# A graph-diffusion kernel on eight cores: one strip of the second chunk turned on the chip, one strip of the own rows loaded transposed

**Profile.** The page is one execution under the profiler, slowest core; times in us unless marked ns, Lnnn a source line. Parts: engine busy times, 40 slices in busy tenths (PEclk is TensorE's granted clock), DMA queues, the critical chain, the costliest instruction groups (busy, mean ns, idle before and its releaser), DMA issues.

```text
span 432.3 us, 7411 instructions; the slowest of 8 cores (429.3 to 432.5 us)
## 1 busy us (share of the span) xinstructions
PE 415.2 (96%) x1906; PEld 323.6 (75%) x1906; DVE 358.7 (83%) x507; ACT 349.1 (81%) x438; POOL 0.9 (0%) x9
## 2 busy tenths in 40 slices
PE   1999999999999999999999899999999999999997
PEld 1545667778888878887777587787878888787796
DVE  1547647998999997999998899988998989899931
ACT  2566657789999988989888798779999889989821
POOL 0000000000000000000000000000000000000000
PEclk9999999999999999999999999999999999999999
DMA  7999999999999999999999999999999999999000
GB/s 196 326 338 338 316 332 337 345 304 332 342 339 309 330 332 342 321 340 330 345 311 338 340 289 325 326 311 345 329 340 319 346 326 340 305 340 333 29 2 25
DMA packets 36760, 130.92 MB, mean 303 GB/s; under 512 B 4336, under 2 KB 4848, under 8 KB 36720
## 3 DMA queue, kind: packets, MB, share of 16 engines
q1 hardware_dynamic: 36720, 130.45, 91.7%
HBM read 130.17 MB, written 0.26 MB: 302 GB/s over the span
## 4 chain that ended last, share of the span: by engine, by line
PE 73%; DMA 13%; DVE 6%; issue 4%; ACT 3%; DVEq 0%; ACTq 0%; SPq 0%
PE ps L931 18%; PE ps L925 17%; PE ps L926 17%; PE ps L918 10%; DMA raw<-adj_nat 9%; PE ps L901 7%; DMA raw<-adj_t 3%; PE ps L946 2%; DVE s_lo L835 2%; DVE lo_slot L835 1%; DMA x<-x_in 1%; PE ps L858 1%; ACT hi L705 1%; DVE s_lo L795 1%; DVE own L829 1%
## 5 line engine op out<-in xcount | busy, mean ns | idle before, releaser
L705 ACT ACTIVATE hi<-raw 128x1024 fp32r<-128x1024 f32 x194 | 199.9, 1052 | 42.1 <-DMA raw<-adj_nat 22.1
L925 PE MATMUL ps<-hi,s_hi 128*128 128x512 f32 x240 | 97.8, 408 | 0.0
L926 PE MATMUL ps<-hi,s_lo 128*128 128x512 f32 x240 | 93.7, 390 | 0.0
L925 PE MATMUL ps<-hi,node_hi 128*128 128x512 f32 x214 | 89.1, 416 | 0.0
L835 DVE TENSOR_TENSOR lo_slot<-raw,hi 128x1024 fp32r<-128x1024 f32 x66 | 80.4, 1219 | 6.5 <-ACT hi L705 5.2
L926 PE MATMUL ps<-hi,node_lo 128*128 128x512 f32 x214 | 83.5, 390 | 0.0
L835 DVE TENSOR_TENSOR more_lo<-raw,hi 128x1024 fp32r<-128x1024 f32 x57 | 68.9, 1217 | 10.5 <-ACT hi L705 7.5
L925 PEld LDWEIGHTS ps<-hi,s_hi 128*128 128x128 f32 x240 | 45.1, 188 | 10.9 <-issue 2.0
L926 PEld LDWEIGHTS ps<-hi,s_lo 128*128 128x128 f32 x240 | 45.1, 188 | 10.4 <-issue 1.6
L835 DVE TENSOR_TENSOR s_lo<-raw,hi 128x1024 fp32r<-128x1024 f32 x36 | 43.9, 1220 | 6.2 <-ACT hi L705 4.6
L925 PEld LDWEIGHTS ps<-hi,node_hi 128*128 128x128 f32 x214 | 40.2, 188 | 10.6 <-issue 2.9
(11 more groups left out here) (75 smaller groups left out, 470.4 us busy)
## 6 DMA issues: line engine op xcount, KB each, us to landing
raw<-adj_nat SPq DMA_DIRECT2D x128, 512.0 KB, 11.9
raw<-adj_t SPq DMA_DIRECT2D x94, 512.0 KB, 14.3
more_raw<-adj_t SPq DMA_DIRECT2D x18, 512.0 KB, 14.5
own<-own_t SPq DMA_DIRECT2D x4, 512.0 KB, 13.4
x<-x_in SPq DMA_DIRECT2D x3, 512.0 KB, 11.8
x<-x_in SPq DMA_DIRECT2D x2, 256.0 KB, 6.4
out<-x SPq DMA_DIRECT2D x2, 128.0 KB, 1.7
w_sb<-w_in SPq DMA_DIRECT2D x1, 64.0 KB, 10.1
```

The costliest lines, as they stand in the source:

```text
L705: nc.scalar.activation(hi_of(u), source(u), ACT.Copy).then_inc(hi_done, 1)
L925: nc.tensor.matmul(ps[:, bank, :], still_hi[:, tile, :], moving, start=first, stop=False)
L926: nc.tensor.matmul(ps[:, bank, :], still_lo[:, tile, :], moving, start=False, stop=False)
```

**Old kernel.**

- median of 3 runs: 433.61 us (433.56 to 435.19)
- the profiled execution's own time, its span: 434.76 us, 432.3 us
- spans of the eight cores: 429.3 to 432.5 us
- TensorE, VectorE, ScalarE busy: 96%, 83%, 81% of the span
- DMA read from HBM: 130.17 MB
- 512 KB loads: adj_nat, adj_t, own_t, x_in: 128, 112, 4, 3 (and 2 of 256 KB)
- chain that ended last: TensorE 73%, DMA 13%, VectorE 6%, issue 4%, ScalarE 3%

**Computes.**

```python
h = relu(layernorm(x))                       # x: 4096 x 128
x_spec = adj.T @ h                           # adj: 4096 x 4096
x = x + adj @ (exp(-evals * t)[:, None] * x_spec)
h = relu(layernorm(x))
sens = exp(-(1 / adj - 1) ** 2 / (2 * 0.5 ** 2))
x = x + where(adj < 1, sens, 0) @ (h @ W + B)
```

**Change tried.** Segment two's order puts tiles 4 to 7 (chunk 1's rows) at places 1, 4, 7 and 9. Those four units are used for the spectrum as before and are also turned by TensorE through PSUM banks 2/3 and 0/1; ScalarE copies them to the last groups of `own`. They become chunk 1's groups 4 to 7, which are no longer loaded and are placed in segment three (three) and four (one). The own rows are turned in segments one and two only; their third strip (groups 8 to 11) now comes transposed from DRAM in four loads, issued in segment three. Own units stand early nine times instead of twelve (4, 3, 2), and three more between the first units of chunk 1. The loads of the last own strip are issued at units 126, 131, 136 and 141 instead of 118, 128, 138 and 146. The last unit of segment four is unit 140 instead of 139.

```diff
+FAR_CHUNK, FAR_STRIP = 1, 1
+FAR_TILES = range(BLOCK * FAR_CHUNK, BLOCK * (FAR_CHUNK + 1))
+FAR_GROUPS = range(GROUPS // STRIPS * FAR_STRIP, GROUPS // STRIPS * (FAR_STRIP + 1))
+FAR_PLACES = (1, 4, 7, 9)
+FAR_EARLY = [(2, 16), (2, 22), (2, 29), (3, 6)]
...
             if (f, at) in OWN_EARLY:
                 units.append((DIFFUSE, 0, OWN_EARLY.index((f, at))))
-    early = len(OWN_EARLY)
-    units += [(DIFFUSE, 1, g) for g in range(early)]
-    units += [(DIFFUSE, 0, g) for g in range(early, GROUPS)]
-    units += [(DIFFUSE, 1, g) for g in range(early, GROUPS)]
+            if (f, at) in FAR_EARLY:
+                units.append((DIFFUSE, FAR_CHUNK, FAR_GROUPS[FAR_EARLY.index((f, at))]))
+
+    known = GROUPS - GROUPS // STRIPS
+    later = iter(range(len(OWN_EARLY), known))
+    for g in range(known):
+        if g not in FAR_GROUPS:
+            units.append((DIFFUSE, 1, g))
+        if g in OWN_AMONG:
+            units.append((DIFFUSE, 0, next(later)))
+    units += [(DIFFUSE, 0, g) for g in range(known, GROUPS)]
+    units += [(DIFFUSE, 1, g) for g in range(known, GROUPS)]
     for m in range(2, CHUNKS):
...
 def tile_order(f):
 
-    order = list(range(TILES))
-    if f > 0:
-        order = order[BLOCK:]
-        for i in range(BLOCK):
-            order.insert(OWN_FROM + OWN_SPACE * i, i)
-    return order
+    if f == 0:
+        return list(range(TILES))
+    placed = {OWN_FROM + OWN_SPACE * i: i for i in range(BLOCK)}
+    if f == FAR_STRIP:
+        placed |= dict(zip(FAR_PLACES, FAR_TILES))
...
-OWN_EARLY = [(f, at) for f in (1, 2, 3) for at in (14, 18, 22, 26)]
-
+OWN_EARLY = [*((1, at) for at in (14, 18, 22, 26)), *((2, at) for at in (12, 19, 25)), *((3, at) for at in (14, 20))]
+
...
-TURNED_STRIPS = STRIPS - 1
-OWN_LOADS = {118: 12, 128: 13, 138: 14, 146: 15}
+TURNED_STRIPS = STRIPS - 2
+TURNED_GROUPS = TURNED_STRIPS * GROUPS // STRIPS
+LAST_STRIP = GROUPS - GROUPS // STRIPS
+OWN_LOADS = {70: 8, 80: 9, 90: 10, 100: 11, 126: 12, 131: 13, 136: 14, 141: 15}
...
+FAR = [AT[SPECTRUM, FAR_STRIP, i, FAR_STRIP] for i in FAR_TILES]
+FAR_LAG = 3
+FAR_BANKS = (2, 0, 2, 0)
+FAR_LAST = AT[DIFFUSE, FAR_CHUNK, FAR_GROUPS[-1]]
+
+KEEP_BANKS = ((2, 0, 6), (2,))
...
+def is_far(u):
+    return UNITS[u][0] == DIFFUSE and UNITS[u][1] == FAR_CHUNK and UNITS[u][2] in FAR_GROUPS
+
+
+LOADED = [u for u, unit in enumerate(UNITS) if unit[0] != MESSAGE and not is_own(u) and not is_far(u)]
 NTH_LOADED = {u: n for n, u in enumerate(LOADED)}
...
-                    if g == min(OWN_LOADS.values()):
-
-                        sp.wait_ge(unit_used, SEG_END[0] + 1)
-                        sp.wait_ge(h_ready, CHUNKS)
-                    sp.dma_start(own[:, g, :], own_t[g - TURNED_STRIPS * GROUPS // STRIPS]).then_inc(own_here, 16)
+                    if g == LAST_STRIP:
+
+
+                        sp.wait_ge(unit_used, FAR_LAST + 1)
+                    sp.dma_start(own[:, g, :], own_t[g - TURNED_GROUPS]).then_inc(own_here, 16)
...
-                if is_own(u):
+                if is_own(u) or is_far(u):
...
+                    if before in FAR:
+
+                        sp.wait_ge(far_turned, FAR.index(before) + 1)
...
+                for n in range(len(FAR)):
+                    if FAR[n] + FAR_LAG == u:
+                        act.wait_ge(far_turned, n + 1)
+
+                        act.wait_ge(unit_used, SEG_END[0] + 1)
+                        act.wait_ge(h_ready, CHUNKS)
+                        nc.scalar.activation(*far_place(n), ACT.Copy).then_inc(far_kept, 1)
...
+                    if u == CHUNK_START[0]:
+
+                        pe.wait_ge(far_kept, len(FAR))
...
+                if u in FAR:
+                    n = FAR.index(u)
+                    wait_source(pe, u)
+                    if n < 2:
+
+                        wait_kept(pe, len(KEEP_BANKS[0]))
+                    else:
+                        pe.wait_ge(far_kept, n - 1)
+                    for j in range(UNIT // P):
+                        last = nc.tensor.transpose(
+                            ps[:, FAR_BANKS[n] + j // BLOCK, j % BLOCK * P:(j % BLOCK + 1) * P],
+                            raw_of(u)[:, j * P:(j + 1) * P], ident[:, :])
+                    last.then_inc(far_turned, 1)
...
+                    if u > FAR[0]:
+
+                        pe.wait_ge(far_kept, min(sum(k < u for k in FAR), len(FAR)))
...
```

More of the change, by code:

```diff
@@ L75, in tile_order @@
 def tile_order(f):
-    order = list(range(TILES))
-    if f > 0:
-        order = order[BLOCK:]
-        for i in range(BLOCK):
-            order.insert(OWN_FROM + OWN_SPACE * i, i)
-    return order
+    if f == 0:
[3 more added lines that the diff above has]
+        placed |= dict(zip(FAR_PLACES, FAR_TILES))
+    others = iter(i for i in range(TILES) if i not in placed.values())
+    return [placed[at] if at in placed else next(others) for at in range(TILES)]
 OWN_FROM, OWN_SPACE = 10, 5
 TILE_ORDER = [tile_order(f) for f in range(len(SEGMENTS))]
-OWN_EARLY = [(f, at) for f in (1, 2, 3) for at in (14, 18, 22, 26)]
+OWN_EARLY = [*((1, at) for at in (14, 18, 22, 26)), *((2, at) for at in (12, 19, 25)), *((3, at) for at in (14, 20))]
+OWN_AMONG = (1, 2, 3)
 MESSAGES_IN = {3: 0, 4: 1, 5: 2, 6: 3}
@@ L95 @@
 H_END = SEG_END[-1]
+CHUNK_START = [min(AT[DIFFUSE, m, g] for g in range(GROUPS)) for m in range(CHUNKS)]
 CHUNK_END = [AT[DIFFUSE, m, GROUPS - 1] for m in range(CHUNKS)]
@@ L98 @@
 LAST = CHUNKS - 1
-TURNED_STRIPS = STRIPS - 1
-OWN_LOADS = {118: 12, 128: 13, 138: 14, 146: 15}
+TURNED_STRIPS = STRIPS - 2
+TURNED_GROUPS = TURNED_STRIPS * GROUPS // STRIPS
+LAST_STRIP = GROUPS - GROUPS // STRIPS
+OWN_LOADS = {70: 8, 80: 9, 90: 10, 100: 11, 126: 12, 131: 13, 136: 14, 141: 15}
 KEPT = [u for u, unit in enumerate(UNITS) if unit[0] == SPECTRUM and unit[2] < BLOCK and unit[3] < TURNED_STRIPS]
 KEPT_BY_DVE = (1,)
-KEEP_BANKS = ((2, 0, 6), (2,), (2,), (2,))
+FAR = [AT[SPECTRUM, FAR_STRIP, i, FAR_STRIP] for i in FAR_TILES]
[3 more added lines that the diff above has]
+KEEP_BANKS = ((2, 0, 6), (2,))
 END = len(UNITS)
@@ L144 @@
 LO_SWITCH = H_END + 3
-LOADED = [u for u, unit in enumerate(UNITS) if unit[0] != MESSAGE and not is_own(u)]
+def is_far(u):
+    return UNITS[u][0] == DIFFUSE and UNITS[u][1] == FAR_CHUNK and UNITS[u][2] in FAR_GROUPS
+LOADED = [u for u, unit in enumerate(UNITS) if unit[0] != MESSAGE and not is_own(u) and not is_far(u)]
 NTH_LOADED = {u: n for n, u in enumerate(LOADED)}
@@ L273, in build_program @@
     adj_t = nc.dram_tensor("adj_t", [LAST, GROUPS, P, UNIT], F32, kind="ExternalInput").ap()
-    own_t = nc.dram_tensor("own_t", [GROUPS // STRIPS, P, UNIT], F32, kind="ExternalInput").ap()
+    own_t = nc.dram_tensor("own_t", [GROUPS - TURNED_GROUPS, P, UNIT], F32, kind="ExternalInput").ap()
     x_in = nc.dram_tensor("x_in", [CHUNKS // 2, P, 2 * BLOCK, C], F32, kind="ExternalInput").ap()
@@ L341, in build_program @@
     own_turned = sem("own_turned")
+    far_turned = sem("far_turned")
+    far_kept = sem("far_kept")
     dve_kept = sem("dve_kept")
@@ L402, in build_program @@
     assert not WHOLE_TILES[-1]
+    far = own[:, -len(FAR_GROUPS):, :]
     def lo_of(u):
@@ L459, in source @@
             return own[:, PARTS * UNITS[u][1] + UNITS[u][2], :]
+        if is_far(u):
+            return far[:, UNITS[u][2] - FAR_GROUPS[0], :]
         return own[:, UNITS[u][2], :] if is_own(u) else raw_of(u)
@@ L464, in wait_own @@
         strip = g * STRIPS // GROUPS
-        if strip == TURNED_STRIPS:
-            eng.wait_ge(own_here, 16 * (g - TURNED_STRIPS * GROUPS // STRIPS + 1))
+        if strip >= TURNED_STRIPS:
+            eng.wait_ge(own_here, 16 * (g - TURNED_GROUPS + 1))
             return
@@ L488, in kept, with far_place @@
             ps[:, keep_bank(n):keep_bank(n) + PIECES, :].rearrange("p b (t n) -> p (b t) n", n=P)
+    def far_place(n):
+        return far.rearrange("p g (t n) -> p (g t) n", t=PIECES)[:, :, n * P:(n + 1) * P], \
+            ps[:, FAR_BANKS[n]:FAR_BANKS[n] + PIECES, :].rearrange("p b (t n) -> p (b t) n", n=P)
     def wait_source(eng, u):
@@ L496, in wait_source @@
             wait_own(eng, UNITS[u][2])
+        elif is_far(u):
+            eng.wait_ge(far_kept, len(FAR))
         else:
@@ L867, in pieces @@
                 tiles = [PIECES * b + i for i in range(PIECES)]
-                return [(a % 2, place(k, WHOLE_K), i, k == 0, k == TILES - 1) for i, k in enumerate(tiles)]
+                return [(a % 2, place(k, WHOLE_K), i, (u, i) == (CHUNK_START[a], 0), k == TILES - 1)
+                        for i, k in enumerate(tiles)]
             def unit(u):
@@ L996 @@
         in_maps.append({
-            "own_t": np.ascontiguousarray(own_turned[TURNED_STRIPS * GROUPS // STRIPS:]),
+            "own_t": np.ascontiguousarray(own_turned[TURNED_GROUPS:]),
             "adj_nat": np.ascontiguousarray(nat),
```

**Outcome.** The kernel now needs 1.2% more time.

| | before | after |
|---|---|---|
| median | 434.01 us (433.56 to 435.24, 5 runs) | 439.43 us (439.21 to 440.1, 5 runs) |
| ratio | 1 | 1.0117, 95% interval 1.0091 to 1.0143 |
| spans of the cores in the profiled execution | 429.3 to 432.5 us | 435.0 to 438.6 us |

A forecast was written before the change was run, and what follows sets the result against it. TensorE was taken to carry the chain from 84.8 us, with loads now binding at segment four's end: 2.5 us later, about 1 us more from the moved own load, 1.4 us back, about +2 us; 435.8 us, range 430.8 to 438.8.

The forecast's parts named there:

- The main cause: Before the end of segment four: four more loads come ahead of it, 6.3 us of transfer.
- the slack at the end of segment four: Segment four's last unit: lands at 221 us, segment ends at 228.6 against 233.6 us, about 4.3 us of slack.
- The load's pace: Segments two to four: a 512 KB load takes 1.58 us at 331 GB/s, carried over 86 loads from unit 44.
- From landing to last matmul: Segment four's last unit: landing to end takes at least about 3.3 us, two conversions and then matmuls.
- The four early turns: Segment two before position 10: four added turns are largely free, as each split unit leaves 0.22 us of slack.
- The turns taken away: Segment three: four turns removed, 3.5 us of TensorE work, all after unit 44 lands at 84.8 us.
- The strongest case for a gain: Whole kernel: if nothing else bound, the 3.5 us of removed turns would give about 430.1 us; faster had chance 0.22.
- What came back: Segment four's end: one more unit without a load stands there, already done, and gives back 1.4 us.

**Why the prediction was wrong.**

The forecast was 435.8 us, slower by 2.2 us, within 430.8 to 438.8 us; measured was 439.43 us, slower by 5.4 us.

**The main cause was named, and is shown.** A load brings a unit of 512 KB, and all engines go through the same list of units. The change keeps the total of bytes but pulls four loads (the third strip, 1024 columns, of the core's own rows) ahead of the end of segment four, the spectrum's last, and drops four of the second chunk that stood behind it. Up to unit 142, the last loaded one ahead of the spectrum turn (TensorE's transposes of the segment's result), there are 142 loads instead of 138. That unit landed at 234.4 instead of 228.4 us on core 0, and the turn started 7.0 us later. With the four loads of the last own strip issued behind segment four instead, the changed kernel took 433.92 us (ratio to before 1.0003, 0.9993 to 1.0012): the whole loss hangs on loads ahead of that point. With the third own strip loaded and nothing else changed, the old kernel took 440.94 us.

**The step that failed: the slack at the end of segment four.** The prediction let the segment's last unit land at 221 us, counted at least 3.3 us from there to its last matmul, and had that at 228.6 us: 4.3 us of slack, so that the segment would end only 2 to 2.5 us later for 6.3 us of added transfer. In the trace of core 0 that unit landed at 223.6 us before and its last matmul ended at 228.3 us, 4.7 us later; in the changed kernel, where the load sets the pace, the same took 4.3 us (229.5 to 233.7 us). So the slack was 0.4 us on core 0 and 1.0 us by the medians of the cores (5.2 and 4.3 us), and the segment ended 5.4 us later (228.3 to 233.7), not 2.5. Two terms were too small.

- The load's pace. The prediction took 1.58 us from the 331 GB/s of one window and carried it over 86 loads from unit 44. The landings give (228.4 - 84.8) / 89 = 1.61 us from unit 44 to unit 142 before, and (234.4 - 85.6) / 93 = 1.60 us after on core 0; by the medians of the cores it is 1.61 us in both. Three hundredths of a microsecond over 86 loads are 2.6 us, most of the slack. The Trainium skill (HBM Reference, Specifications (TRN2)) gives an effective share of about 358 GB/s per core with both cores of a pair streaming. The traces of the kernels before and after have 325 to 334 GB/s in the long loading stretches of core 0, with all eight cores streaming, and the measured rate is what counts here.
- From landing to last matmul: 4.3 us instead of 3.3. In the changed kernel segment four's last unit landed at 229.5 us. ScalarE first did an operation of the message weights (L749) and converted the unit behind it; VectorE's part and the last two matmuls followed (core 0 after, from the timelines of the three engines):

```profile
229.50 1.05 ACT L749 ACTIVATE work<-work 128x1024 f32<-128x1024 f32 x1
230.45 1.04 ACT L760 ACTIVATE hi<-raw 128x1024 fp32r<-128x1024 f32 x1
231.67 1.23 DVE L890 TENSOR_TENSOR lo_slot<-raw,hi 128x1024 fp32r<-128x1024 f32 x1 [0.68 <-ACT hi L760]
233.04 0.70 PE L990 MATMUL ps<-lo_slot,node_hi 128*128 128x512 f32 x2 [0.24 <-DVE lo_slot L890]
```

Unit 142 met the same on VectorE. In the old kernel, its way from the landing at 228.4 us to the turn's start at 232.5 us took 4.1 us, with a weights operation (L823) in front of its low part:

```profile
228.35 1.22 DVE L835 TENSOR_TENSOR s_lo<-raw,hi 128x1024 fp32r<-128x1024 f32 x1
229.49 1.22 DVE L823 SCALAR_TENSOR_TENSOR own<-own,work 128x1024 f32<-128x1024 f32 x1
230.62 1.22 DVE L835 TENSOR_TENSOR lo_slot<-raw,hi 128x1024 fp32r<-128x1024 f32 x1
```

Rows that were there to read would have said so directly. In the old kernel ScalarE waits for the DMA at 228.54 us for unit 142 and at 229.92 us for the next, so these loads were already consumed as they landed. The prediction read the chain of core 0, which names no load behind 85 us, and let TensorE's own work carry it to the end. The chains of the seven other cores do name one, landing at 237.2 to 239.7 us.

**The four early turns were not free.** They had been counted as largely hidden behind loads. The spectrum turn behind segment two started 3.1 us later on core 0 for 3.5 us of turns (before, then after):

```profile
127.33 1.03 PE L858 MATMUL ps<-ident,work 128*128 128x128 f32 x8
130.42 1.04 PE L913 MATMUL ps<-ident,work 128*128 128x128 f32 x8
```

With the third strip loaded and no early turns it started at 127.81 us. In the changed kernel this cost nothing at the end, because the loads set the pace again in segment four: with these turns the turn behind segment four started at 239.55 us, without them at 239.84 us.

**The turns taken away gave nothing.** With the DMA engines at a share of 0.99 to 1.00, less work for TensorE could not bring the last loads of segment four earlier. The strongest case for a gain, 430.1 us, needed TensorE to bound all the way from 85 us, and the early turns to be hidden. With the four late loads out of the way the kernel took 433.92 us, no faster than before: most of the 3.5 us saved in segment three had been paid in segment two.

**What came back was more than forecast.** The prediction counted 1.4 us for the one unit already done ahead of the turn. Behind it the cores took 2.6 us less (195.64 against 198.28 in the median). It is work, not waiting: TensorE's busy time behind the turn fell from 193.0 to 190.4 us in the median, and it idled about 5 us there in both. Of the moved work 1.7 us can be named: one unit more is done ahead of the turn, and a whole one (1.72 us) of the second chunk is among those brought forward. On cores 0, 2 and 7 TensorE's granted clock was 0.94 from 233 to 262 us before and 1.00 after, but the other five had 1.00 in both, so this can't be the whole rest. The last 0.9 us go with the new unit order (195.3 to 195.9 us in all three kernels that have it) and were not taken apart further.

**The sum with the measured terms**, core 0: unit 142 lands 6.0 us later, and the turn, which now has one more unit (1.36 us) in front of it, starts 7.0 us later; 3.1 us come back behind it: +3.9 us, 432.5 to 436.4. The median of the cores' spans rose by 5.0 us, from 431.3 to 436.3. The measured time is that of the slowest core. That was core 3 in the profiled execution after (438.6 us; its turn started at 241.9 us, the latest of all). Before, core 3 had been the fastest, at 429.3 us.

**A second limit, seen in one run.** With the third strip turned again beside the second chunk's strip, 138 loads stood ahead of unit 142 as before the change, but the kernel took 437.28 us and not 434. TensorE, busy for 53.90 of 53.90 us in segment three on the slowest core, fell so far behind that few of the ten buffers for loads came free: a mean of 5.1 loads were under way in segments three and four, against 7.1 before. With two or three loads under way the DMA share was 0.81 and 0.90. That left 3.5 us of DMA time unused on the median core, and unit 142 landed 3.6 us later. Still open is what more buffers would have given, as no run tried them.

**What to carry to other kernels.**

When DMA and TensorE are both near 100%, count loads up to each point where one engine catches the other, not bytes in total: moving four loads of 512 KB across one such point cost 5.4 us with equal work and equal bytes. Read the slack at such a point from the engine that takes the data first (does it wait for the DMA there?), not from a rate carried over a hundred loads, where 2% is already 3 us. Look at the chain of waits on every core, as here the slowest core's was the only one of eight that showed no load at the tight stretch. And put side loads that are needed late, like the last own strip, behind the tight point: a change of four issue places gave all of the loss back.

**What the runs showed of the hardware.**

- With all eight cores streaming, loads of 512 KB landed one per 1.61 us in the median of the cores, steadily: over 89 loads before and 93 after.
- The DMA share fell when few loads were under way. In the run with the third strip turned again it was 0.81 with two loads of 512 KB under way, 0.90 with three, 0.97 with four and 0.98 to 1.01 with five or more, from 128 to 232 us on all cores.
- DMA time that went unused while buffers were full was not made up there: 3.5 us of it on the median core, and the same load number landed 3.6 us later (231.8 against 228.3 us).
- Which core is slowest changed from execution to execution: in the five of the changed kernel it was core 3, 5, 1, 6 and 5. In the profiled executions core 3 ended first before (429.3 us) and last after (438.6 us).
